# A mixture-of-experts stage whose first two products go from f32 to three f16 passes, with weights split on the chip

**Profiler page.** One profiled execution on the slowest core, in us unless ns is written; L12 is line 12 of the kernel. 1 busy time (PEld: TensorE's weight loads), 2 busy tenths in 40 slices (PEclk: granted clock), 3 DMA queues, 4 the chain that ended last, 5 costly groups with the idle time before them and its releaser, 6 DMA issues. The chain is left out here.

```text
span 4246.1 us, 56597 instructions
## 1 busy us (share of the span) xinstructions
PE 3411.3 (80%) x16875; PEld 2038.3 (48%) x16876; DVE 2215.5 (52%) x4674; ACT 1188.1 (28%) x2091; POOL 1208.5 (28%) x1244
## 2 busy tenths in 40 slices
PE   2777777775886776888699968788854999999998
PEld 1111111114665664555466646566643666666565
DVE  2777777784544345577565545555555222222222
ACT  2111111102332223333255533332415221222121
POOL 2111111102333312223245420100100455555554
PEclk7555555557998767989799979999966999999999
DMA  4433232222111642111234311101120555555553
GB/s 92 82 62 83 58 78 55 52 24 62 41 43 60 202 159 81 59 45 60 69 95 113 68 40 47 43 30 40 40 65 20 141 146 130 157 129 145 154 148 92
DMA packets 291828, 351.55 MB, mean 83 GB/s; under 512 B 47434, under 2 KB 226700, under 8 KB 290700
## 3 DMA queue, kind: packets, MB, share of 16 engines
q1 hardware_dynamic: 149900, 191.02, 13.7%
q10 hardware_dynamic: 94208, 99.43, 10.2%
q0 software_dynamic: 47616, 59.84, 8.2%
HBM read 235.72 MB, written 118.59 MB: 83 GB/s over the span
## 5 line engine op out<-in xcount | busy, mean ns | idle before, releaser
L418 DVE TENSOR_REDUCE b_m<-b_sc 128x2 f32<-128x1024 f32 x512 | 612.2, 1219 | 255.3 <-PE b_sc L291 252.4
L291 PE MATMUL b_sc<-b_ks,b_qs 48*128 48x512 f16 x1024 | 495.7, 589 | 240.7 <-DMA b_ks<-k 135.1
L2291 PE MATMUL k_h<-k_w,k_xT 128*128 x1280 | 578.5, 595 | 0.7 <-DVE k_xT L2358 0.7
L2366 DVE TENSOR_TENSOR k_it<-k_h,k_sl 128x512 f32<-128x512 f32 x160 | 110.7, 692 | 628.0 <-ACT k_sl L2338 628.0
L291 PEld LDWEIGHTS b_sc<-b_ks,b_qs 48*128 48x128 f16 x1024 | 68.9, 107 | 617.3 <-DVE b_m L418 425.4
L2378 POOL DMA_INDIRECT out_dram<-k_y,k_di x160 | 256.2, 1601 | 341.4 <-DMA out_dram<-k_y,k_di 166.6
L2291 PEld LDWEIGHTS k_h<-k_w,k_xT 128*128 128x128 f32 x1280 | 231.7, 191 | 232.4 <-issue 232.3
L2276 PE MATMUL k_yp<-k_wo,k_iT 128*128 x1280 | 303.6, 380 | 0.9 <-ACT k_iT L2330 0.9
L2276 PEld LDWEIGHTS k_yp<-k_wo,k_iT 128*128 128x128 f32 x1280 | 230.7, 190 | 26.8 <-issue 1.6
L42 PE MATMUL s_yp<-s_w2s,s_hs 128*128 128x256 f16 x1536 | 202.2, 293 | 40.8 <-ACT s_hs L1125 26.4
L2338 ACT ACTIVATE k_sl<-k_h 128x512 f32<-128x512 f32 x160 | 95.7, 598 | 463.7 <-PE k_h L2291 463.7
(11 more groups left out here) (354 smaller groups left out, 6006.6 us busy)
## 6 DMA issues: line engine op xcount, KB each, us to landing
k_w<-in_L_ffn_w_dram SPq DMA_DIRECT2D x128, 512.0 KB, 4.6
k_wo<-in_L_ffn_wo_dram SPq DMA_DIRECT2D x64, 512.0 KB, 5.9
g_w<-in_L_ffn_W_dram SPq DMA_DIRECT2D x16, 1024.0 KB, 7.2
b_qs<-q ACTq DMA_DIRECT2D x24, 512.0 KB, 13.5
a_xt<-in_L_attn_x_dram SPq DMA_DIRECT2D x8, 1024.0 KB, 6.9
xs<-a_xs ACTq DMA_DIRECT2D x16, 512.0 KB, 4.0
q_rows<-a_qrow ACTq DMA_DIRECT2D x8, 1024.0 KB, 6.7
q<-a_q ACTq DMA_DIRECT2D x16, 512.0 KB, 6.7
```

Source lines behind the costliest of these rows:

```text
L291: last = pe.matmul(sc[t % 2][:, j, :], qs[ub][:, h0 + j, P * c:P * c + P], ks[ub][:, h0 + j, :], start=True, stop=True)
L418: dve.tensor_reduce(m[ub][:, c, h0:h0 + HG], sc[t % 2][:], AX.X, ALU.max).then_inc(m_ok, 1)
L2291: last = pe.matmul(h[u % 2][:, m, :], xT[u % 2][:, k, :], w01[:, place, m, k, :], start=(k == 0), stop=(k == DC - 1))
L2366: dve.tensor_tensor(it[u % 2][:], h[u % 2][:, 1, :], sl[:], ALU.mult).then_inc(it_ok, 1)
```

**Timings so far.**

| what | before |
|---|---|
| time, median of 3 runs | 4256.34 us (4253.37 to 4271.0) |
| span of the profiled execution | 4246.1 us |
| TensorE / VectorE / ScalarE / GpSimd busy, share of the span | 80% / 52% / 28% / 28% |
| last stage: tiles | 160 |
| 3800 to 3900 us: TensorE / VectorE / ScalarE / GpSimd busy | 99.91 / 27.88 / 20.20 / 51.89 us |
| the same stretch: granted TensorE clock, DMA share, GB/s | 1.00, 0.54, 142 |
| DMA landing of an add to the output, min / median / max | 3.7 / 3.9 / 7.4 us |
| ScalarE, 128 x 512 f32: Silu / copy, mean of one | 598 / 586 ns |

**Computes.**

```python
def _L1_ffn_ref(inputs, gate_kernel, w0, w1, wo):
    x = inputs.reshape(b * s, e)                                  # 8192 x 256
    weights, selected = jax.lax.top_k(gate_logits, TOP_K)         # TOP_K = 2 of 64
    weights = jax.nn.softmax(weights.astype(jnp.float32), axis=-1)
...
    sorted_x = jnp.take(x, token_idx, axis=0)
    h0 = jax.lax.ragged_dot(sorted_x, w0, group_sizes)            # w0, w1: 64 x 256 x 512
    h1 = jax.lax.ragged_dot(sorted_x, w1, group_sizes)
    inter = jax.nn.silu(h0) * h1
    out_sorted = jax.lax.ragged_dot(inter, wo, group_sizes)       # wo: 64 x 512 x 256
...
    out = jnp.einsum('BKE,BK->BE', per_tok.astype(jnp.float32), weights)
```

**Patch.** The first two products take f16 operands in two parts each, high and low, in three passes (high x high, high x low, low x high) in place of f32 operands. The x part is split by VectorE as it leaves xp. The weights are split for each tile: ScalarE writes the high part, scaled by 256, for the tile two ahead, and VectorE the low part for the tile one ahead; there are two such pairs of buffers. Silu and the product with h1 undo the scale. Scaling y moves from VectorE to ScalarE, and the product with h1 moves by one tile in VectorE's order. The table of tiles gets four entries more, for the look ahead past the end. `product`, unchanged, issues one matmul for each of the three pairs of parts.

```diff
@@ second_mixture @@
-        g.te = sb("k_te", [1, 2, TILES], I32)
+        g.te = sb("k_te", [1, 2, TILES + QUAD], I32)
...
@@ place_rows @@
+                pool.memset(g.te[:, 0, TILES:TILES + QUAD], E1 - 1).then_inc(g.te_end, 1)
+                pool.memset(g.te[:, 1, TILES:TILES + QUAD], QUAD - 1).then_inc(g.te_end, 1)
...
@@ -2189,7 +2191,8 @@
         xg = [sb(f"k_xg{u}", [P, ROW1]) for u in range(R)]
         wk = [sb(f"k_wk{u}", [P, K2]) for u in range(R)]
         wr = [sb(f"k_wr{u}", [P, 1]) for u in range(R)]
-        xT = [sb(f"k_xT{u}", [P, DC, P]) for u in range(2)]
+        xT = [[sb(f"k_xT{u}{p}", [P, DC, P], F16) for p in ("h", "l")] for u in range(2)]
+        w16 = [[sb(f"k_w16_{u}{p}", [P, 2, DC, MLP], F16) for p in ("h", "l")] for u in range(2)]
         sl = sb("k_sl", [P, MLP])
         it = [sb(f"k_it{u}", [P, MLP]) for u in range(2)]
         iT = sb("k_iT", [P, MC, P])
@@ -2201,13 +2204,22 @@
         t_in, w_in = g.t_in, g.w_in
         x_in = [g.sem(f"k_x_in{u}") for u in range(R)]
         put = [g.sem(f"k_put{u}") for u in range(R)]
-        wk_ok, wr_ok, si_ok, di_ok, xp_ok, xT_ok, h_ok, sl_ok, it_ok, ip_ok, iT_ok, yp_ok, y_ok = (
-            g.sem("k_" + n) for n in ("wk", "wr", "si", "di", "xp", "xT", "h", "sl", "it", "ip", "iT", "yp", "y"))
+        wk_ok, wr_ok, si_ok, di_ok, xp_ok, xT_ok, h_ok, sl_ok, it_ok, ip_ok, iT_ok, yp_ok, y_ok, w_hi, w_lo = (
+            g.sem("k_" + n) for n in ("wk", "wr", "si", "di", "xp", "xT", "h", "sl", "it", "ip", "iT", "yp", "y", "w_hi", "w_lo"))
 
         def last_quad(eng):
 
             eng.wait_ge(t_in, NTAB)
+            eng.wait_ge(g.te_end, 2)
             return eng.value_load(nq[0:1, 0:1], min_val=T * K2 // P // R - 1, max_val=TILES // R - 1)
+
+        def ahead(q, u):
+            return (q, u + 2) if u + 2 < R else (q + 1, u + 2 - R)
+
+        def of_tile(eng, what, q, u):
+
+            at = te[:].rearrange("o s (q u) -> o s q u", u=R)
+            return eng.value_load(at[:, what, q, u:u + 1], min_val=0, max_val=(E1, R)[what] - 1)
 
         with nc.Block() as block:
             @block.sync
@@ -2264,7 +2276,7 @@
 
                 def x_by_column(q, u):
                     pe.wait_ge(x_in[u], q * 16 + 16)
-                    pe.wait_ge(xT_ok, q * R + u)
+                    pe.wait_ge(xT_ok, q * (2 * R) + 2 * u)
                     for k in range(DC):
                         last = pe.transpose(xp[:, k, :], xg[u][:, P * k:P * k + P], g.ident[:])
                     last.then_inc(xp_ok, 1)
@@ -2282,28 +2294,21 @@
                         last = pe.transpose(ip[:, k, :], it[u % 2][:, P * k:P * k + P], g.ident[:])
                     last.then_inc(ip_ok, 1)
 
-                def first_products(q, u, e, place):
+                def first_products(q, u):
                     i = q * R + u
-                    pe.wait_ge(xT_ok, i + 1)
-                    pe.wait_ge(w_in, e * W_DMAS + W_DMAS)
+                    pe.wait_ge(xT_ok, i * 2 + 2)
+                    pe.wait_ge(w_lo, i * 2 + 2)
                     for m in range(2):
                         for k in range(DC):
-                            last = pe.matmul(h[u % 2][:, m, :], xT[u % 2][:, k, :], w01[:, place, m, k, :],
-                                             start=(k == 0), stop=(k == DC - 1))
+                            last = product(pe, h[u % 2][:, m, :], [x[:, k, :] for x in xT[u % 2]],
+                                           [w[:, m, k, :] for w in w16[u % 2]], k == 0, k == DC - 1)
                     last.then_inc(h_ok, 1)
 
-                def expert_of(q, u):
-                    at = te[:].rearrange("o s (q u) -> o s q u", u=R)
-                    return (pe.value_load(at[:, 0, q, u:u + 1], min_val=0, max_val=E1 - 1),
-                            pe.value_load(at[:, 1, q, u:u + 1], min_val=0, max_val=R - 1))
-
                 def place_before(q, u, back):
-                    at = te[:].rearrange("o s (q u) -> o s q u", u=R)
                     q, u = (q, u - back) if u >= back else (q - 1, u - back + R)
-                    return pe.value_load(at[:, 1, q, u:u + 1], min_val=0, max_val=R - 1)
+                    return of_tile(pe, 1, q, u)
 
                 def tile(q, u, first=False):
-                    e, place = expert_of(q, u)
                     if not first or u >= 2:
                         before = place_before(q, u, 2)
                     x_by_column(q, u)
@@ -2311,7 +2316,7 @@
                         last_product(q * R + u, q, u, before)
                     if not first or u >= 1:
                         product_by_column(q * R + u, u + 1)
-                    first_products(q, u, e, place)
+                    first_products(q, u)
                 for u in range(R):
                     tile(0, u, True)
                 with pe.Fori(1, m + 1) as q:
@@ -2325,52 +2330,85 @@
             def _(act):
                 m = last_quad(act)
 
-                def by_column(i):
-                    act.wait_ge(ip_ok, i)
+                def high_weights(q, u):
+                    e, place = of_tile(act, 0, q, u), of_tile(act, 1, q, u)
+                    act.wait_ge(w_in, e * W_DMAS + W_DMAS)
+                    for n in range(2):
+                        act.mul(w16[u % 2][0][:, n, :, :].rearrange("p c n -> p (c n)"),
+                                w01[:, place, n, :, :].rearrange("p c n -> p (c n)"), WS).then_inc(w_hi, 1)
+
+                def y_out(q, u):
+                    i = q * R + u
+                    act.wait_ge(yp_ok, i + 1)
+                    act.wait_ge(wr_ok, i + 1)
+                    act.wait_ge(put[u], q * 16)
+                    act.mul(y[u][:], yp[u % 2][:], wr[u][:, 0:1]).then_inc(y_ok, 1)
+
+                def by_column(q, u):
+                    act.wait_ge(ip_ok, q * R + u + 1)
                     act.copy(iT[:].rearrange("p a b -> p (a b)"), ip[:].rearrange("p a b -> p (a b)")).then_inc(iT_ok, 1)
 
                 def tile(q, u, first=False):
                     i = q * R + u
-                    if not first or u >= 1:
-                        by_column(i)
                     act.wait_ge(h_ok, i + 1)
                     act.wait_ge(it_ok, i)
-                    act.activation(sl[:], h[u % 2][:, 0, :], ACT.Silu).then_inc(sl_ok, 1)
+                    act.activation(sl[:], h[u % 2][:, 0, :], ACT.Silu, scale=1.0 / WS).then_inc(sl_ok, 1)
+                    high_weights(*ahead(q, u))
+                    if not first or u >= 1:
+                        y_out(*((q, u - 1) if u else (q - 1, R - 1)))
+                    by_column(q, u)
+                for u in range(2):
+                    high_weights(0, u)
                 for u in range(R):
-                    tile(0, u, True)
+                    tile(0, u, first=True)
                 with act.Fori(1, m + 1) as q:
                     for u in range(R):
                         tile(q, u)
-                by_column(m * R + R)
+                y_out(m, R - 1)
 
             @block.vector
             def _(dve):
                 m = last_quad(dve)
 
-                def y_out(q, u):
-                    dve.wait_ge(yp_ok, q * R + u + 1)
-                    dve.wait_ge(put[u], q * 16)
-                    dve.tensor_scalar(y[u][:], yp[u % 2][:], wr[u][:, 0:1], None, ALU.mult).then_inc(y_ok, 1)
+                def low_weights(q, u):
+                    place = of_tile(dve, 1, q, u)
+                    for n in range(2):
+                        dve.wait_ge(w_hi, q * (2 * R) + 2 * u + n + 1)
+                        dve.scalar_tensor_tensor(
+                            out=w16[u % 2][1][:, n, :, :].rearrange("p c n -> p (c n)"),
+                            in0=w01[:, place, n, :, :].rearrange("p c n -> p (c n)"), scalar=WS,
+                            in1=w16[u % 2][0][:, n, :, :].rearrange("p c n -> p (c n)"),
+                            op0=ALU.mult, op1=ALU.subtract).then_inc(w_lo, 1)
+
+                def product_of(q, u):
+                    i = q * R + u
+                    dve.wait_ge(sl_ok, i + 1)
+                    dve.wait_ge(ip_ok, max(i - 1, 0) if isinstance(i, int) else i - 1)
+                    dve.scalar_tensor_tensor(out=it[u % 2][:], in0=h[u % 2][:, 1, :], scalar=1.0 / WS, in1=sl[:],
+                                             op0=ALU.mult, op1=ALU.mult).then_inc(it_ok, 1)
 
                 def tile(q, u, first=False):
                     i = q * R + u
+                    hi, lo = xT[u % 2]
                     dve.wait_ge(xp_ok, i + 1)
-                    dve.tensor_copy(xT[u % 2][:], xp[:, 0:DC, :]).then_inc(xT_ok, 1)
+                    dve.wait_ge(h_ok, max(i - 1, 0) if isinstance(i, int) else i - 1)
+                    dve.tensor_copy(hi[:], xp[:, 0:DC, :]).then_inc(xT_ok, 1)
+                    dve.wait_ge(xT_ok, i * 2 + 1)
+                    dve.tensor_tensor(lo[:], xp[:, 0:DC, :], hi[:], ALU.subtract).then_inc(xT_ok, 1)
+                    if not first or u >= 1:
```

(22 more changed lines are left out.)

**After the run.** New time over old: 1.0243, so slower.

The changed kernel takes 4359.28 us (median of 4 runs, 4358.2 to 4368.27) against 4258.77 us before: ratio 1.0243, 95% interval 1.0221 to 1.0265. It is slower by about 100 us, outside the forecast range.

What follows compares the result with a forecast made beforehand. The prediction took GpSimd's chain of adds as the new bound: 4.96 us plus 0.67 us for slow landings, 5.63 us a tile against 5.82. That gains 0.19 us a tile, 30 us in all: 4225 us, range 4145 to 4295 us.

Steps and rivals of the forecast that it cites:

- TensorE's share: Last stage: first two products of a tile fall from 3.62 to 2.68 us, so TensorE needs about 4.9 us a tile.
- VectorE and ScalarE below TensorE's pace: Last stage: VectorE needs some 4.3 us a tile, ScalarE roughly 4 us, both below TensorE's 4.9, so neither sets the pace.
- The limit: Last stage: GpSimd's adds to the output, each waiting for the landing before, set the pace at about 5.63 us a tile.
- the chain of adds: GpSimd's adds to the output in the last stage, each waiting for the add before to land: 5.63 us a tile.
- Slow landings from weight loads: Last stage: weight loads in flight delay landings of adds, 0.67 us a tile spread over 144 tiles, and remain.
- The lower clock: TensorE, waiting for buffers, is granted clock 0.8: 6.1 us a tile, 45 us more, 4300 us; chance of slower 0.22.
- the way to the other side: How the kernel could get slower: TensorE's granted clock falls to 0.8, giving 4300 us; chance of slower 0.22.
- GpSimd slowed by VectorE: A VectorE three times as busy slows GpSimd, also toward a slower kernel; no size given; chance of slower 0.22.
- The way to the faster side: Slow landings hide better in the four y buffers, TensorE sets the pace, time nears 4140 us; no separate chance.

**Why the prediction was wrong.**

The main cause, as measured: the gather of each tile stands behind an add in GpSimd's order, and the change took away the time that this ring of add, gather, turn of x, last product and y had. With the gather put ahead of the add, and nothing else changed, the kernel took 4268.8 us instead of 4359.28: 90 of the 100 us that were lost. (The ring binds by way of slow landings: with the gather where it was and nearly no weight traffic the kernel took 4225.03 us. The two gains overlap and don't add up.)

- **TensorE's share: right but for 0.15 us a turn.** The forecast cut TensorE's turn from 5.82 to about 4.9 us by taking twelve f16 matmuls at 0.223 us, 2.68 us, for the f32 ones at 3.62 us. A turn without a wait took 5.04 us. The f16 matmuls took 2.59 us; but the 3.62 us were busy time with the tail of the last matmul, and in the timeline the f32 ones held up the next turn of x for only 3.43 us (3803.19 to 3806.62 us), so 0.84 us were saved and not 0.94. The matmuls got cheaper; TensorE didn't get to use it.
- **VectorE and ScalarE below TensorE's pace: right by their busy time, and beside the point.** A split pass of 1,024 elements took 1.22 us (1.15 forecast). But what ScalarE got to do shifted y within a turn: its end lay 2.69 us behind the start of the turn of x in the kernel before and 3.79 us behind it in the changed one. A busy share of 53% (ScalarE) or 61% (VectorE) says nothing on when in the turn an engine delivers. With y scaled between the two casts, and the table looked up ahead of Silu, the kernel took 4321.63 us, 38 us less.
- **The limit: the step that failed.** The forecast took the chain of adds, each waiting for the landing before it, as the limit, at 5.63 us a tile. In the changed kernel adds waited for a landing 18 times, not 52. The forecast counted the waits of GpSimd, and not what hangs on GpSimd: the gather behind the add, and TensorE behind the gather. That ring spans two turns. Worked out from the traces, it needs an estimated 2.7 (turn of x to y) + 1.0 (y to add, where y is the last that the add waits for) + 2.65 (add to gather) + 3.4 (median landing) = 9.8 us in the kernel before, of the 11.6 us of two turns: 1.9 us of slack. After, it needs 3.8 + 1.0 + 2.8 + 3.3 = 10.9 us, while two of TensorE's new turns are 10.1 us. So it was over by 0.8 us even with a landing of the usual length. The chain of adds shows once the gather stands ahead of the add and VectorE's pass for the low part of the weights is left out: 5.72 us a tile, 4225.39 us, with the landings of adds 36.7% of the chain that ended last. The forecast had its size about right for a GpSimd that VectorE doesn't slow, and its place wrong: with the gather ahead and the pass kept, a tile took 5.99 us.
- **Slow landings from weight loads: right as a cause, wrong in who pays.** The forecast charged them to adds only, 0.67 us a tile, as before the change. In the changed kernel 34 waits of TensorE for gathered rows of over 2 us make 133.1 us, against 13.2 us before. With the weights of the later experts loaded for 8 of 128 partitions only, which leaves most of them out of the result, the changed kernel fell by 134 us to 4225.03 us and 4 such waits were left; the same edit took only 19 us off the kernel before. The loads are the same in both kernels; the slack that hid them is gone. The edit shortens the landings of gathers and of adds alike, so the 134 us aren't the gathers' alone.
- **The lower clock: named as the way to the other side, and it came.** Its condition was put as 0.8 over the whole stage; it was 0.94 from 3400 to 4200 us, in short pieces behind the waits. After a wait of 3.77 us the clock averaged 0.65 over 4.5 us, most of it at 1.2 GHz, and the last product took 3.00 us instead of 1.89. From 3350 to 4300 us the clock fell to that level 28 times, each time during a wait for rows of 2.4 to 5.2 us or within about 1 us after it. The page "TensorE: Matmul & The Clock Gate" of the Trainium skill, section "HAM oscillation — how this bites in real kernels", tells of DMA waits between groups of matmuls that put TensorE back to half rate again and again; this trace agrees. TensorE was busy 874.1 us in the 160 turns of the stage, 5.46 us a turn against 5.04, so the slow pieces cost an estimated 68 us; by the granted clock alone, 0.06 of the stage's 1041 us was lost, it would be 62. No run held the clock up by itself, so this share rests on the trace.
- **GpSimd slowed by VectorE: named, real, and put at nothing in the sum.** An add took 1.74 us instead of 1.60, the copy of its row numbers 0.42 us instead of 0.22. That is 0.35 us a tile on top of the 4.96 us that the forecast read as the shortest distance between two adds: 5.3 us, above TensorE's 5.04 even without a wait. Leaving out VectorE's pass for the low part of the weights took 33 us off the changed kernel (4326.14 us; 20 us in the stage of the profiled run), and some 45 us off the one with the gather moved. With nearly no weight traffic, GpSimd's own queue set the pace at 5.75 us a tile: its adds then waited for y 6 times and for a landing once, and the copy took 0.68 us. The page "SBUF — State Buffer" of the Trainium skill, section "SBUF: two separate sides", says that a VectorE instruction with two SBUF inputs and a GpSimd instruction that reads SBUF take turns on one pair of ports, a whole instruction at a time. The split reads two tensors from SBUF, the copy of the row numbers one, and the times of GpSimd's add and copy fell back to 1.60 and 0.22 us without the split: the trace agrees.
- **The way to the faster side: its time has no working.** With TensorE setting the pace, the forecast's own 150 us less give 4106 us, not 4140. Neither came.

The account of the stage: 160 turns at 5.04 instead of 5.82 us give -125 us; waits for rows 172.9 instead of 20.1 us, +153 us; the slow clock, by the estimate above, +68 us. Together +96 us, against 98.7 us measured between the two profiled stages.

What stays open: with the gather ahead there were still 20 waits over 2 us (77.9 us). The trace shows adds that wait for the landing of the one before (111.8 us), and GpSimd slowed by VectorE; with the second gone 15 were left (59.5 us). No run left out the weight traffic and VectorE's low pass together, so how near to 5.04 us a tile the ring could come is not shown, nor how the loss splits between the ring and GpSimd's own queue where both are tight.

**What to carry to other kernels.**

A stage that one engine fills can hold a ring through other engines and DMAs that is nearly as long as its turns. Before the bounding engine is made faster, add up that ring over the number of turns that it spans (here y, add, gather, landing, turn of x: 9.8 of 11.6 us) and take the slow landings, not the median. Add up the queue of the engine that issues the DMAs too: 4.96 us of GpSimd's were hidden under TensorE's 5.82, and 5.3 are not under 5.04. And look at what stands behind what in the queue of the engine that issues the DMAs: a load that feeds the bounding engine shouldn't stand behind a store that waits for that engine's result. Moving it was worth 90 us here.

**What the hardware showed that was not expected.**

- A gather of 128 rows whose usual landing is 3.3 us took 6.33 us when the three loads of 1.5 MB in all were issued within 1 us of it; the DMA share was 1.02 at 307 GB/s. A stage at a mean DMA share of 0.50 has such stretches.
- GpSimd's short instructions grow beside VectorE's split: the copy of 128 row numbers took 0.22 us without it, 0.42 us on average in the changed kernel and up to 1.26 us, about the 1.22 us of one split pass.
- One wait costs twice: 3.77 us of it, and 1.1 us more in the last product alone after it, as the clock had fallen.
- With the weights loaded for 8 of 128 partitions there were still 96 waits for rows, 85.5 us in all, yet the clock stayed at 0.99: many short waits left it up, the long ones didn't.
